# Output projection and router behind the first expert tile, and the set-up work of ScalarE dealt out anew, in a cross-attention and mixture-of-experts layer

### Which function is being tuned?

```python
x = x + mha(layernorm(x), ctx, ctx, Wq, bq, Wk, bk, Wv, bv, Wo, bo)   # softmax(QK/sqrt(8))V, then Wo
z = layernorm(x)
probs = softmax(z @ Wr + br)
top_p, top_i = top_k(probs, 2)
cw = sum(one_hot(top_i, 8) * top_p[..., None], axis=-2)
h = relu(einsum('bsh,ehd->bsed', z, W1) + b1)
y = einsum('bsed,edh->bseh', h, W2) + b2
out = x + einsum('bseh,bse->bsh', y, cw)
```

### What does the change do?

- TensorE: the output projection and the router of a batch move behind the first hidden and down tile of the beat; VectorE's residual, top two and ScalarE's router exponential move in the same way behind their first tile, and GpSimd's first low part ahead of its combining. In early beats the value projection moves behind the second pair of scores.
- Batches 1 to 3: ScalarE writes q and k whole into places of their own (unused g_t), and GpSimd makes their high parts as well as the low ones. GpSimd's set-up order changes: the b1 columns go ahead of batch 3's split.
- The high parts of W2 are made by GpSimd, not by ScalarE; the parts of W1 and W2 are spread over beats 4 to 10 by a table.
- All shift rows are sent by SyncE; ScalarE sent those of batches 0 and 1. SyncE stacks batches 2 and 3 later, in beats 5 and 7.
- Filling matmuls: 2 for 4 and 6 for 8 in two places of the start. VectorE's order of the first low part and normalisation of batch 1 is swapped.

```diff
@@ -42,16 +42,17 @@
 ENDING = BEATS * (B - 1) + HEADS
 SPREAD = 4
-FIRST_SHIFTS = 2
 FIRST_ADDED = EARLY
 LOADS_QK_BIAS, LOADS_W2, LOADS_TAIL = 2, 4, 4
 FIRST_WEIGHTS = slice(0, 2), slice(2, E)
 LATE_WEIGHTS = slice(4, 6), slice(6, E)
 LAST = B - 1
 PICK_STEPS = 2
-SPLITS, SPLIT_HI_FROM, SPLIT_LO_FROM = 4, 5, 6
+SPLITS, SPLIT_W1_FROM = 4, 6
+WEIGHT_PARTS = {4: (0,), 5: (1,), 6: (2,), 7: (3,), 8: (4, 5), 9: (6,), 10: (7,)}
 BIAS_SUM, FOLD_BIAS = range(3, 7), 7
-BUSY_IDENT, BUSY_LOADS, BUSY_STACK, BUSY_BEATS = 6, 4, 8, 2
+BUSY_IDENT, BUSY_LOADS, BUSY_STACK, BUSY_BEATS = 6, 2, 6, 2
...
@@ -427,6 +430,12 @@
         def qk_bank(b):
             return s_bank[1][:, :, :].rearrange("p t s -> p (t s)") if b.n < EARLY else misc[:, :]
+        def whole_of(b):
+            if b.n < EARLY:
+                first = 0 if b.n == 1 else 2 * b.n
+                return g_t[:, first, :], g_t[:, first + 1, :]
+            return q_whole[:, :], k_whole[:, :]
         def y_of(b):
             return (o_bank[:, :, :].rearrange("p g s -> p (g s)") if b.n == LAST - 1 else y_bank)[:, 0:S]
...
@@ -499,7 +508,7 @@
                     rows = slice(k * TILES // SPLITS, (k + 1) * TILES // SPLITS)
                     sp.dma_start(w1_in[:, rows, :], W1[:, rows, :]).then_inc(w1_loaded, 16)
-            def stack(b):
+            def stack(b, between=None):
                 if b.n >= QK_BUFS:
@@ -509,9 +518,14 @@
                 else:
                     sp.wait_ge(q_rows_ready, b.n + 1)
                     sp.wait_ge(k_rows_ready, b.n + 1)
-                sp.wait_ge(qk_hi_ready, 2 * b.n)
+                if b.n < EARLY:
+                    sp.wait_ge(qk_early_hi, 2 * b.n)
+                else:
+                    sp.wait_ge(qk_hi_ready, 2 * (b.n - EARLY + 1))
                 stack_whole(Qs, q_hi, (0, 1), b.buf, b.par)
                 stack_whole(Ks, k_hi, (0, 2), b.buf, b.par)
+                if between:
+                    between()
                 sp.wait_ge(qk_lo_ready, 2 * b.n)
                 stack_whole(Qs, q_lo, (2,), b.buf, b.par)
                 stack_whole(Ks, k_lo, (1,), b.buf, b.par)
@@ -543,14 +557,15 @@
             load_small()
             load_down()
-            stack(Batch(1))
-            stack(Batch(2))
+            stack(Batch(1), lambda: shift(Batch(0), 0))
             load_hidden()
             for t in beats:
                 if t == SCORES + 2:
                     sp.wait_ge(p_ready, HG + 1)
-                    stack(Batch(EARLY - 1))
+                    stack(Batch(2))
+                if t == SCORES + 4:
+                    stack(Batch(3))
                 b = late(t, OUT)
                 if b:
...
@@ -565,7 +580,7 @@
                     stack(b)
                 for half in range(2):
                     b = at(t, SHIFTS[half])
-                    if b and b.n >= FIRST_SHIFTS:
+                    if b and (b.n, half) != (0, 0):
                         shift(b, half)
                 b = at(t, COMBINED)
...
@@ -615,11 +630,17 @@
                                             .broadcast_to([P, 2, 2]))
                 last.then_inc(b1_cols_ready, 1)
-            def weights_low(k):
+            def split_weights(k):
+                if k < SPLITS:
+                    pool.wait_ge(w2_loaded, 16 * LOADS_W2)
                 rows = slice(k % SPLITS * TILES // SPLITS, (k % SPLITS + 1) * TILES // SPLITS)
                 w_lo, w_in, w_hi = ((w2_lo, w2_in, w2_hi), (w1_lo, w1_in, w1_hi))[k // SPLITS]
-                pool.wait_ge(w_hi_ready, k + 1)
+                if k < SPLITS:
+                    pool.tensor_copy(w_hi[:, rows, :], w_in[:, rows, :]).then_inc(w2_hi_ready, 1)
+                    pool.wait_ge(w2_hi_ready, k + 1)
+                else:
+                    pool.wait_ge(w1_hi_ready, k - SPLITS + 1)
                 pool.tensor_tensor(w_lo[:, rows, :], w_in[:, rows, :], w_hi[:, rows, :].bitcast(F32), ALU.subtract)\
                     .then_inc(w_lo_ready, 1)
...
@@ -684,9 +709,18 @@
                     .then_inc(v_cols_ready, 1)
             def query_key_low(b):
-                pool.wait_ge(qk_hi_ready, 2 * b.n)
-                for whole, hi, lo in ((q_whole, q_hi, q_lo), (k_whole, k_hi, k_lo)):
-                    pool.tensor_tensor(lo[:, b.par, :], whole[:, :], hi[:, b.par, :].bitcast(F32),
+                if b.n < EARLY:
+                    pool.wait_ge(qk_whole_ready, 2 * b.n)
+                    if b.n > 1:
+                        before = Batch(b.n - 2)
+                        pool.wait_ge(stacked[before.buf], 16 * stack_dmas(before))
+                    for whole, hi in zip(whole_of(b), (q_hi, k_hi)):
+                        pool.tensor_copy(hi[:, b.par, :], whole).then_inc(qk_early_hi, 1)
+                    pool.wait_ge(qk_early_hi, 2 * b.n)
+                else:
+                    pool.wait_ge(qk_hi_ready, 2 * (b.n - EARLY + 1))
+                for whole, hi, lo in zip(whole_of(b), (q_hi, k_hi), (q_lo, k_lo)):
+                    pool.tensor_tensor(lo[:, b.par, :], whole, hi[:, b.par, :].bitcast(F32),
                                        ALU.subtract).then_inc(qk_lo_ready, 1)
...
@@ -701,10 +735,9 @@
             query_rows(2)
             first_root(Batch(1))
             pad_values(0)
+            pad_values(1)
             first_root(Batch(2))
             first_root(Batch(3))
-            pad_values(1)
-            pad_values(2)
             for t in beats:
                 b = later(t, NORM)
...
@@ -718,12 +751,20 @@
                 m, q = during(t, MAXIMA)
                 if m and q % 2 == 1:
                     split_maxima(m, q // 2)
-                b = early(t, 1)
-                if b:
-                    query_key_low(b)
                 if t == 1:
                     pad_values(3)
+                if t == 2:
+                    spread_b1()
+                if t in range(EARLY - 2):
+                    query_key_low(Batch(t + 1))
+                if t == 0:
+                    pad_values(2)
+                if t == 3:
+                    query_key_low(Batch(EARLY - 1))
                     query_rows(3)
+                h, hq = experts(t, HIDDEN)
+                if h:
+                    second(h, QUAD * hq)
                 b = before_last(t, ROUTER)
                 if b:
                     combine_weights(b)
...
@@ -736,26 +777,22 @@
                         add_bias(Batch(n))
                 if b and b.n >= FIRST_ADDED:
                     add_bias(b)
-                h, hq = experts(t, HIDDEN)
                 if h:
                     for n in range(QUAD * hq, QUAD * hq + QUAD):
-                        if not low_on_vector(h, n):
-                            second_part(h, n)
+                        if n > QUAD * hq:
+                            second(h, n)
                         if t == ENDING + 1 and n == QUAD * hq:
                             inverse_root(Batch(LAST), 1)
                         if t == ENDING + 2 and n == QUAD * hq:
                             x2_low(Batch(LAST))
                 if t == ENDING + 2:
                     combine_weights(Batch(LAST))
-                if t == 2:
-                    spread_b1()
-                if t == 4:
+                if t == 6:
                     pool.memset(zero_rows[:, :, :], 0.0).then_inc(zero_rows_ready, 1)
                     for e in range(E):
                         pool.memset(expert_no[:, e:e + 1], float(e)).then_inc(const_ready, 1)
-                if 0 <= t - SPLIT_LO_FROM < SPLITS:
-                    weights_low(2 * (t - SPLIT_LO_FROM))
-                    weights_low(2 * (t - SPLIT_LO_FROM) + 1)
+                for k in WEIGHT_PARTS.get(t, ()):
+                    split_weights(k)
         @block.scalar
...
@@ -774,18 +811,12 @@
             def take_shift(b, half):
                 act.wait_ge(shift_ps[half], b.n + 1)
                 act.activation(shift_rows[:, half, :], misc[0:2 * HG, S:2 * S], ACT.Copy).then_inc(shift_ready[half], 1)
-                if b.n < FIRST_SHIFTS:
-                    g = group_of(b, half)
-                    act.wait_ge(shift_ready[half], b.n + 1)
-                    act.dma_start(Qs[b.buf][64 * g + 3:64 * g + 64:16, :, :].bitcast(F32),
-                                  shift_rows[:, half, :].bitcast(F32)).then_inc(shifts_in[half], 16)
-            def weights_high(k):
-                act.wait_ge(*((w2_loaded, 16 * LOADS_W2), (w1_loaded, 16 * SPLITS))[k // SPLITS])
-                rows = slice(k % SPLITS * TILES // SPLITS, (k % SPLITS + 1) * TILES // SPLITS)
-                w_in, w_hi = ((w2_in, w2_hi), (w1_in, w1_hi))[k // SPLITS]
-                act.activation(w_hi[:, rows, :], w_in[:, rows, :], ACT.Copy).then_inc(w_hi_ready, 1)
+            def hidden_weights_high(k):
+                act.wait_ge(w1_loaded, 16 * SPLITS)
+                rows = slice(k * TILES // SPLITS, (k + 1) * TILES // SPLITS)
+                act.activation(w1_hi[:, rows, :], w1_in[:, rows, :], ACT.Copy).then_inc(w1_hi_ready, 1)
```

(73 more changed lines are left out.)

### What does the profiler show before the change?

One profiled execution on the slowest core, in us unless ns is written; L12 is line 12 of the kernel. 1 busy time (PEld: TensorE's weight loads), 2 busy tenths in 40 slices (PEclk: granted clock), 3 DMA queues, 4 the chain that ended last, 5 costly groups with the idle time before them and its releaser, 6 DMA issues.

```text
span 263.4 us, 6250 instructions
## 1 busy us (share of the span) xinstructions
PE 232.6 (88%) x2192; PEld 180.6 (69%) x2192; DVE 190.8 (72%) x482; ACT 179.8 (68%) x453; POOL 158.3 (60%) x335
## 2 busy tenths in 40 slices
PE   6785887885989899989999999999999989988993
PEld 6663354553557687767777876777677767987992
DVE  7567566865667778777867887778787655886983
ACT  4377369886648786888587857786778677574651
POOL 6677514598317884688457946684658426365351
PEclk9999599998589999999999999999999999999999
DMA  5476513104150314130513040005002200200200
GB/s 173 146 222 230 166 45 117 30 2 135 35 177 2 123 41 167 42 122 5 162 33 131 6 162 22 2 7 161 20 6 53 114 20 4 81 0 25 80 22 20
DMA packets 15679, 20.49 MB, mean 78 GB/s; under 512 B 2640, under 2 KB 12832, under 8 KB 15520
## 3 DMA queue, kind: packets, MB, share of 16 engines
q1 hardware_dynamic: 14704, 19.63, 23.2%
q10 hardware_dynamic: 944, 0.46, 0.6%
HBM read 11.89 MB, written 1.11 MB: 49 GB/s over the span
## 4 chain that ended last, share of the span: by engine, by line
PE 57%; ACT 17%; DVE 9%; POOL 6%; issue 5%; DMA 2%; SPq 1%; ACTq 1%; POOLq 0%
PE turn_bank L1324 15%; PE y_bank L1337 12%; PE o_bank L1358 9%; PE s_bank L1383 7%; PE misc L1193 6%; ACT probs L796 5%; ACT g_hi L772 3%; DVE negm L996 2%; ACT x2n L766 2%; PE o_bank L1337 2%; DMA Qs<-shift_rows 1%; SPq L471 1%; PE misc L1280 1%; DVE g_t L1009 1%; ACT shift_rows L776 1%
## 5 line engine op out<-in xcount | busy, mean ns | idle before, releaser
L996 DVE TENSOR_REDUCE negm<-turn_bank 128x2 f32<-128x512 f32 x128 | 82.5, 687 | 42.3 <-PE turn_bank L1389 42.1
L677 POOL TENSOR_TENSOR g_lo<-g_t,g_hi 128x256 fp32r<-128x256 f32 x104 | 74.4, 739 | 21.0 <-ACT g_hi L772 20.8
L796 ACT ACTIVATE probs<-s_bank 128x512 f32<-128x512 f32 x128 | 68.5, 586 | 16.1 <-PE s_bank L1383 15.0
L772 ACT ACTIVATE g_hi<-g_t 128x256 fp32r<-128x256 f32 x128 | 51.3, 416 | 35.7 <-DVE g_t L1009 34.9
L1009 DVE SCALAR_TENSOR_TENSOR g_t<-turn_bank,b_neg,cw_b 128x256 f32<-128x256 f32 x128 | 56.4, 477 | 10.3 <-PE turn_bank L1324 9.4
L1383 PE MATMUL s_bank<-Qs,Ks 32*128 32x256 f32 x256 | 35.5, 342 | 11.2 <-ACT probs L796 8.8
L1324 PE MATMUL turn_bank<-x2T_hi,w_hi 128*128 128x256 f32 x128 | 40.6, 317 | 1.0 <-DVE g_t L1009 0.9
L1383 PEld LDWEIGHTS s_bank<-Qs,Ks 32*128 32x128 f32 x256 | 21.4, 193 | 25.3 <-ACT probs L796 15.3
L1358 PE MATMUL o_bank<-probs,v_pad 128*32 128x256 f32 x512 | 36.9, 408 | 0.0
L1324 PE MATMUL turn_bank<-x2T_hi,w_lo 128*128 128x256 f32 x128 | 35.8, 280 | 0.0
L1324 PE MATMUL turn_bank<-x2T_lo,w_hi 128*128 128x256 f32 x128 | 35.7, 279 | 0.0
(11 more groups left out here) (171 smaller groups left out, 418.2 us busy)
## 6 DMA issues: line engine op xcount, KB each, us to landing
cw_b<-cw_scratch SPq DMA_DIRECT2D x6, 768.0 KB, 5.3
cw_b<-cw_scratch SPq DMA_DIRECT2D x10, 256.0 KB, 3.6
Ks<-k_hi SPq DMA_DIRECT2D x16, 128.0 KB, 2.1
Qs<-q_hi SPq DMA_DIRECT2D x14, 128.0 KB, 2.1
x_all<-in_x_dram SPq DMA_DIRECT2D x8, 128.0 KB, 3.1
Ks<-k_lo SPq DMA_DIRECT2D x8, 128.0 KB, 2.1
Qs<-q_lo SPq DMA_DIRECT2D x8, 128.0 KB, 2.1
cw_b<-in_L_ffn_W_dram SPq DMA_DIRECT2D x1, 1024.0 KB
```

The lines of the kernel that those rows point to most:

```text
L677: pool.tensor_tensor(g_lo[:, n % G_BUFS, :], g_t[:, n % G_BUFS, :], g_hi[:, n % G_BUFS, :].bitcast(F32), ALU.subtract).then_inc(g_lo_ready ...
L772: act.activation(g_hi[:, n % G_BUFS, :], g_t[:, n % G_BUFS, :], ACT.Copy).then_inc(g_hi_ready, 1)
L796: act.activation(probs[:, h % P_BUFS, :, :], s_bank[h % 2][:, :, :], ACT.Exp, scale=EXP_SCALE).then_inc(p_ready, 1)
L996: dve.tensor_reduce(negm[:, b.par, :, maxima_head(b, h)], scores_bank(b, h), AX.X, ALU.max, negate=True).then_inc(negm_ready, 1)
```

### What were the times without the change?

| | before |
|---|---|
| median of 3 runs | 262.22 us (262.13 to 264.1) |
| the profiled execution, its own time | 265.23 us |
| its span | 263.4 us |
| mean granted TensorE clock | 0.966 |
| TensorE matmul busy | 232.6 us (88%) |
| VectorE busy | 190.8 us (72%) |
| ScalarE busy | 179.8 us (68%) |
| GpSimd busy | 158.3 us (60%) |

### What happened to the run time?

The kernel now needs 1.4% less time.

The kernel after takes 260.41 us (median of 19 runs, 257.84 to 262.71) beside 263.11 us of the kernel before (19 runs). The ratio is 0.986, 95% interval 0.9832 to 0.9888: 1.4%, or 3.7 us of 263, faster. It leaves out six executions of the kernel after, at 262.03 to 262.71 us, that count as slow, and by the medians of all runs the kernel is 2.7 us faster. The profiled execution took 259.36 us with a span of 257.6 us.

What follows compares the result with a forecast made beforehand. TensorE was taken to bound the kernel from 90 to 120 us, and handovers between ScalarE, GpSimd and TensorE before that. 262.2 - 2.5 (steady stretch) - 2 (start) - 1.2 (weights) = 256.5 us, range 252 to 261 us.

Steps and rivals of the forecast that it cites:

- The start: Set-up: ScalarE's 1.25 us idle and shift-row sending, and TensorE's 1.16 us wait for b1 columns, go; counted 2 us.
- The steady stretch: Beats from 90 to 120 us: an expert tile hides most of TensorE's 4.1 us router and output-projection waits; counted 2.5 us.
- The weights: Between 40 and 50 us, four of eight weight copies leave ScalarE, busy 9.26 of 10 us; counted 1.2 us.
- The prediction's rival: From 50 to 60 us, nearly full GpSimd delays beat, batch 4's stack and shift some 3 us: 265 us; chance 0.07.

### Why was the prediction right in direction and wrong in its sum?

Forecast were 256.5 us within 252 to 261; measured were 260.41 us, 1.4% faster than before. The direction held, and the time lies in the range near its upper end. The sum was wrong in three of its terms.

**The main cause of the gain is the earlier start of TensorE's product with the b1 columns, a set-up tile made by GpSimd: 24.81 us, where it was 28.03 us.** Two things make up these 3.22 us. ScalarE's relief brings the scores just ahead of the product from 26.37 to 24.37 us, 2.00 us. And the columns, which stood behind the split of batch 3's q and k on GpSimd, are ready in time, so that TensorE's wait of 1.16 us for them is gone. With the columns alone put back behind that split in the changed kernel (where the split also makes the high parts), the product started at 28.17 us again, behind a wait of 3.12 us, the clock fell, and the whole gain was gone (ratio 1.0123 to the kernel before, where the change has 0.986).

In the profile of the kernel after, the clock adds to it: the beat behind the product takes 3.44 us and not 5.67 us, as the granted clock stays at 1.00 where it had been 0.50 from 26.9 to 33.8 us. The timed gain does not rest on all of that. With VectorE's order at the start put back in the changed kernel, the clock fell from 25.9 to 29.3 us in the profile, the same beat took 4.69 us, and the kernel took 260.35 us all the same. Of the five kernels with the columns ahead of the split, only the changed kernel itself shows no fall between 24 and 35 us.

- *The start, forecast at 2 us.* Right as a mechanism, too small as a size: in the two profiles the kernel after is 5.45 us ahead at the second product. It was counted that ScalarE's wait of 1.25 us and its DMA issue, and TensorE's wait of 1.16 us, go. The first two are one and the same stretch: ScalarE was sending the shift row for 1.12 us of the 1.25, and k_lo, which the forecast names, had ended before that. What fell short was the size: 3.22 us against 2, and the clock behind it, which the forecast does not price at this place, 2.23 us in these profiles. Filling the same idle time in the old kernel with matmuls of the identity, with its old waits left, held the clock, shortened that beat from 5.67 to 3.16 us and made the kernel 0.5% faster (interval 0.1% to 0.9%).
- *The parts work as a chain.* ScalarE's relief brings the first probs 2.0 us earlier (25.24 to 23.23 us). That is worth nothing while the columns gate TensorE at 28 us, as the kernel with them put back shows. The columns moved alone gave 0.5% (interval 0.1% to 0.9%): the product then started at 26.82 us, right behind scores that started at 26.38 us, as late as before. Together they gave 1.4%.
- *The steady stretch, forecast at 2.5 us.* Wrong. The waits of the router and of the output projection did vanish, but TensorE's waits from 88 to 215 us are 7.0 us before and 7.0 us after: 3.5 us now stand at the scores for VectorE's gates. VectorE puts the residual or the top two behind its first gate now, and the three other gates behind those; the next scores, which reuse the gates' banks, wait for these gates. The order alone, in the kernel before, gave a ratio of 1.0034 (0.9991 to 1.0076), and the way from the heads of batch 3 to those of batch 7 takes 98.64 us in the old order and 99.3 us in the new one: it costs 0.65 us where 2.5 us were to be saved. The step that failed was to take named waits for time that can be saved, without asking which engine would be the next to hold the same beat.
- *The weights, forecast at 1.2 us.* Right where it was looked for and given back later. ScalarE made the eight copies from 39.06 to 53.58 us, not all of them between 40 and 50 us; the four that left it stood in the beats at 39 and 44 us. The beat from the third to the fourth product with the columns takes 3.44 us and not 4.47 us, 1.0 us less. But from the fourth product to the heads of batch 0 it takes 6.45 us and not 5.78 us: VectorE's four instructions for the folded bias, among them a cast of 1.35 us that took 0.21 us with the weights dealt as before, now run beside GpSimd's work on W2 and take 2.57 us and not 0.91 us, and TensorE's scores wait 1.18 us for the maxima behind them. The prediction's rival, GpSimd's new load delaying what follows, was real, at 0.7 us and not 3; its path was VectorE beside GpSimd near 39 us, and not, as stated there, the roots of the layer norms behind the bias and the weights.
- *The number.* That the time came out in the range is in part luck. A saving of 2.5 us that turned into a loss of 0.65 us, and one of 1.2 us of which 0.1 to 0.4 us was left, were made up for by a start that brought more than was counted.
- *What became of the rest.* The spans of the two profiles differ by 5.8 us, the timed runs by 3.7. The profiled execution of before took 265.23 us, 2.1 us above the median of its kernel: a second fall of the clock lasted from 64.5 to 74.8 us in it. In the kernel with only the order changed, whose profiled execution (263.65 us) was a typical one, that fall lasted from 64.9 to 68.3 us. Against that one the change is 5.55 us ahead at the heads of batch 0, but 4.3 us at the heads of batch 2: in the profile after, the same fall lasts from 57.6 to 64.4 us, twice as long. It is likely, but was not tried apart, that this takes the part back.

What stays open: why the kernel with the columns put back is slower than before in the timed runs (its three slower executions had a mean clock of 0.959 to 0.966, its profiled one 0.980); and how much of the timed gain the weights carry (with the old deal the changed kernel had a ratio of 0.9909, interval 0.9883 to 0.9935, which touches that of the change). Open is also what the start of the kernel does. The changed kernel with the old order, and that with the old deal of the weights, showed a fall of the clock at 11 us in their profiles, of 6.8 and 3.4 us. There VectorE's normalisation of batch 1 ended at 11.38 and 11.45 us, and TensorE waited 1.9 and 2.0 us for it; in the profile after, with as few filling matmuls, it ended at 10.36 us, TensorE waited 1.4 us, and the clock held. Six of the 19 executions of the kernel after took 262.03 to 262.71 us; whether they had this fall, and whether the two filling matmuls that were dropped at each of two places would prevent it, was not tried.

### What carries over to other kernels?

A wait of one engine for another is worth its length only if the next one in line does not hold the same beat: add up all waits of the stretch, and ask what the moved work now stands in front of on the other engines. On TensorE, a gap in the set-up costs twice where the clock falls behind it (here a beat of 5.67 us beside 3.44 us), so price the stretch behind the gap as well, at both clocks. Where work moves to GpSimd, look at which VectorE instructions will run beside it. And where an early head start has to pass a gate, such as one small set-up tile made late on a slow queue, move the gate first.

### What did the runs show of the hardware?

- In the falls seen here the granted clock goes to 0.50 and back to 1.00, half and all of it: eight small matmuls took 1.89 us at the one and 1.05 us at the other. Ahead of the first fall in the kernel before, TensorE was busy 0.51 of 2 us from 24 to 26 us. The Trainium skill, "TensorE: Matmul & The Clock Gate", Part 1, says that the clock is either 1.2 or 2.4 GHz and follows how busy the array has been of late; the run with the idle time filled, whose clock stayed at 1.00 there, agrees. Which gap will cost the clock cannot be told from these rows: the kernel after was busy 0.59 of 2 us from 22 to 24 us and kept it, and with VectorE's order put back TensorE was busy 1.01 of 2 us from 22 to 24 us and 1.22 from 24 to 26 us, and it fell at 25.9 us.
- Such falls differ in length from kernel to kernel: the first one lasted 6.8 us before and 3.4 us with the columns moved alone, the second 3.4 us (order alone) to 10.2 us (before). Within one kernel the mean granted clock goes with the time: of 23 executions of the kernel before in one series, the three with a mean clock of 0.966 took 265.12 to 265.29 us, and the ten with 0.980 took 262.04 to 263.22 us.
- VectorE's normalisation of batch 1, two instructions, took 0.75 us in the profile after and 1.28 us in the kernel with only the set-up changed, where it started at 10.10 us and GpSimd cleared v_pad from 10.29 to 11.24 us. In all nine profiles it took 0.59 to 1.36 us and ended 0.08 to 0.18 us behind the end of the clearing that ran beside it. The Trainium skill, "SBUF — State Buffer", "Who interferes with whom", says that such a VectorE instruction can use a port that it shares with GpSimd, and then waits for the whole of a GpSimd instruction that came first; these ends agree with it, and so does the cast for the folded bias, which ended 0.08 us behind GpSimd's subtraction after 1.35 us, where it took 0.21 us without one beside it. Nothing here was run to test it alone.
